# Turning the next pair's edges and adjacency behind y instead of between f and q, with the copies and the degree transfers moved

### What is the reference?

```
deg = sum(adj, -1);  agg = (adj @ x) / max(deg, 1e-6)
x   = layernorm(x + relu(concat([x, agg]) @ W.T))
# hypergraph convolution, used twice (W1 to 512, W2 back to 256)
H   = (adj != 0);  w = adj[:, 0, :]
Dn  = 1 / (H @ w) where > 0;  Be = 1 / sum(H, axis=1)
conv(x, W, b) = Dn * (H @ (Be * (H.T @ (x @ W.T)))) + b
h   = layernorm(relu(conv(x, W1, b1))) * gamma + beta
out = layernorm(x + conv(h, W2, b2) + x)
```

### What was edited?

In each step TensorE turns the edges and then the adjacency of pair c+1 right behind y of pair c; before, it turned the adjacency and then the edges between f and q. ScalarE scales the adjacency between the two copies of y, copies the turned adjacency ahead of the turned x, and scales the turned edges behind the products of the present edges, ahead of the relu. VectorE marks edges and inverts the counts earlier. GpSimd's low part of the adjacency is made one step earlier, and its pick of the hub rows ahead of an inverse root. The degrees lie in DRAM with the graph as the inner index, so that they are stored in pieces of 8 bytes and read in pieces of 1 KB, and their store stands ahead of the output's.

```diff
-        dn_wide = sb("dn_wide", [P, 2, 2, P])
+        dn_wide = sb("dn_wide", [P, 2, P, 2])
-        dn_rows = nc.dram_tensor("dn_rows", [2, 2, P], fp32, kind="Internal").ap()
+        dn_rows = nc.dram_tensor("dn_rows", [2, P, 2], fp32, kind="Internal").ap()
 # SyncE
-                    sp.dma_start(dn_rows[slot].rearrange("g p -> p g"), dn[:, slot]).then_inc(s_dn_row[slot], 16)
+                sp.dma_start(dn_rows[slot], dn[:, slot]).then_inc(s_dn_row[slot], 16)
-                row = dn_rows[slot:slot + 1].to_broadcast([P, 2, P])
+                row = dn_rows[slot:slot + 1].to_broadcast([P, P, 2])
                     spread_dn(i, c + 1)
+                if live(i, c + 2):
+                    store_dn(i, c + 2)
                 if live(i, c - 3):
                     sp.wait_ge(s_out, nth(i, c - 3, 2, 1))
...
-                if live(i, c + 2):
-                    store_dn(i, c + 2)
 # GpSimd
-                if live(i, c):
-                    pool.wait_ge(s_adj_t, nth(i, c))
-                    pool.wait_ge(s_adj_hi, nth(i, c))
-                    slot = c % 2
-                    low_part(adj_t_split[LOW][:, slot], adj_t[:, :], adj_t_split[HIGH][:, slot], s_adj_lo)
+                if is_step(i, c, 0):
+                    low_adj(0, 0)
...
+                if live(i, c + 2) and later(i, c, 1):
+                    pick(i, c + 2)
                 if live(i, c - 3):
                     inverse_root(i, c - 3, rstd2[:, (c - 3) % 2], veps2, s_veps2, s_rstd2)
-                if live(i, c + 2) and later(i, c, 1):
-                    pick(i, c + 2)
+                if live(i, c + 1) and later(i, c, 1):
+                    low_adj(i, c + 1)
 # ScalarE
-                    for g in range(2):
-                        copy_yb(i, c, g)
+                    copy_yb(i, c, 0)
+                    if live(i, c + 1):
+                        scale_adj(i, c + 1)
+                    copy_yb(i, c, 1)
...
                 if live(i, c + 1) and later(i, c, 1):
+                    copy_adj_t(i, c + 1)
                     copy_x_t(i, c + 1)
-                    scale_adj(i, c + 1)
+                    act.wait_ge(s_g_ps, nth(i, c))
+                    scale_edges(i, c + 1)
                 if live(i, c - 1):
                     relu_h(i, c - 1, 0)
                     relu_h(i, c - 1, 1)
                     square_h(0)
                     square_h(1)
-                if live(i, c + 1):
-                    copy_adj_t(i, c + 1)
-                    scale_edges(i, c + 1)
 # VectorE
                     low_yb(i, c, 0)
+                if live(i, c + 2):
+                    mark_edges(i, c + 2)
                 if live(i, c - 2):
...
-                if live(i, c + 2):
-                    mark_edges(i, c + 2)
+                if live(i, c + 1):
+                    invert_counts(i, c + 1)
                 if live(i, c):
                     scale_g(i, c)
...
-                if live(i, c + 1):
-                    invert_counts(i, c + 1)
 # TensorE, turn_adj: the edges first
                 for g in range(2):
-                    nc.tensor.transpose(ps_adj_t[:, g * P:(g + 1) * P], adj_n[:, g], ident[:, :])
-                for g in range(2):
-
-                    last = mm(ps_edges_t[:, g, 0:P + 2], edges[:, c % 2, g], ident_ones[:, :], start=True, stop=True)
+
+                    mm(ps_edges_t[:, g, 0:P + 2], edges[:, c % 2, g], ident_ones[:, :], start=True, stop=True)
+                for g in range(2):
+                    last = nc.tensor.transpose(ps_adj_t[:, g * P:(g + 1) * P], adj_n[:, g], ident[:, :])
 # TensorE, step
                 if live(i, c + 1):
+                    turn_adj(i, c + 1)
                     turn_x(i, c + 1)
...
-                if live(i, c + 1):
-                    turn_adj(i, c + 1)
```

More of the change, by code:

```diff
@@ L328, in store_dn @@
                 sp.wait_ge(s_dn, nth(i, c))
-                with nc.allow_non_contiguous_dma(reason="128 numbers of each graph"):
-                    sp.dma_start(dn_rows[slot].rearrange("g p -> p g"), dn[:, slot]).then_inc(s_dn_row[slot], 16)
+                sp.dma_start(dn_rows[slot], dn[:, slot]).then_inc(s_dn_row[slot], 16)
             def spread_dn(i, c):
@@ L408, in pick, with low_adj @@
                     .then_inc(s_picked, 1)
+            def low_adj(i, c):
+                pool.wait_ge(s_adj_t, nth(i, c))
+                pool.wait_ge(s_adj_hi, nth(i, c))
+                slot = c % 2
+                low_part(adj_t_split[LOW][:, slot], adj_t[:, :], adj_t_split[HIGH][:, slot], s_adj_lo)
             def widen(wide, col):
@@ L447, in step @@
                             .then_inc(s_x1_b2, 1)
+                if is_step(i, c, 0):
+                    low_adj(0, 1)
             pick(0, 0)
@@ L459, in copy_adj_t @@
                 if not later(i, c, FIRST):
-                    nc.scalar.activation(dn_wide[:, c].rearrange("p g e -> p (g e)"), ps_dn, ACT.Copy)\
+                    nc.scalar.activation(dn_wide[:, c].rearrange("p e g -> p g e"), ps_dn.rearrange("p (g e) -> p g e", g=2),
+                                         ACT.Copy)\
                         .then_inc(s_dn_first, 1)
@@ L563, in step @@
                     square_h(1)
-                if live(i, c + 1):
-                    copy_adj_t(i, c + 1)
-                    scale_edges(i, c + 1)
+                if is_step(i, c, 0):
+                    copy_adj_t(0, 1)
+                    scale_edges(0, 1)
                 if live(i, c):
@@ L660, in scale_g @@
                     dve.wait_ge(s_f_ps, nth(i, c - 4, 2, 1))
-                nc.vector.tensor_tensor(g_sb[:, c % 4], ps_g.rearrange("p (g e) -> p g e", g=2), dn_wide[:, c % 2],
-                                        ALU.mult).then_inc(s_g, 1)
+                nc.vector.tensor_tensor(g_sb[:, c % 4], ps_g.rearrange("p (g e) -> p g e", g=2),
+                                        dn_wide[:, c % 2].rearrange("p e g -> p g e"), ALU.mult).then_inc(s_g, 1)
             def invert_counts(i, c):
```

### What did one profiled run look like?

The page is one execution under the profiler, slowest core; times in us unless marked ns, Lnnn a source line. Parts: engine busy times, 40 slices in busy tenths (PEclk is TensorE's granted clock), DMA queues, the critical chain, the costliest instruction groups (busy, mean ns, idle before and its releaser), DMA issues.

```text
span 433.2 us, 10081 instructions
## 1 busy us (share of the span) xinstructions
PE 417.7 (96%) x2995; PEld 386.2 (89%) x2995; DVE 380.0 (88%) x1228; ACT 289.2 (67%) x689; POOL 229.9 (53%) x334
## 2 busy tenths in 40 slices
PE   6899999999999999999999999999999999999992
PEld 3789999899999999999999999999989999999991
DVE  3587888999999999999999999999989999999885
ACT  3665676666776766676767667776756777676572
POOL 1265565466565445656544556555456655544541
PEclk9999999999999999999999999999999999999998
DMA  6535254564365563455677554354855456311102
GB/s 183 156 25 61 32 70 59 82 79 84 68 59 68 81 82 73 83 71 63 64 73 83 85 76 72 70 59 67 81 78 80 77 69 55 55 38 38 38 25 74
DMA packets 47902, 30.70 MB, mean 71 GB/s; under 512 B 10749, under 2 KB 47370, under 8 KB 47882
## 3 DMA queue, kind: packets, MB, share of 16 engines
q1 hardware_dynamic: 46794, 29.28, 46.8%
q10 hardware_dynamic: 1088, 1.18, 0.9%
HBM read 22.03 MB, written 8.42 MB: 70 GB/s over the span
## 4 chain that ended last, share of the span: by engine, by line
PE 83%; DVE 6%; DMA 5%; issue 3%; POOL 1%; ACT 1%; another core or an unknown queue 0%; POOLq 0%; DVEq 0%; ACTq 0%
PE bank L968 40%; PE bank L1065 20%; PE bank L980 6%; PE bank L1043 5%; PE bank L1001 3%; PE bank L940 3%; DMA dn_rows<-dn 2%; PE bank L1079 2%; DMA dn_wide<-dn_rows 2%; PE bank L958 2%; DMA adj_sb<-in_adj_dram 1%; PE bank L884 1%; PE bank L961 1%; PE bank L893 1%; DVE stats L674 1%
## 5 line engine op out<-in xcount | busy, mean ns | idle before, releaser
L394 POOL TENSOR_TENSOR rstd<-veps,minus_half 128x2 f32<-128x2 f32 x64 | 46.8, 731 | 113.8 <-DVE veps L683 113.8
L482 ACT ACTIVATE h<-bank,vec_cols 128x256 f32<-128x256 f32 x128 | 53.7, 470 | 47.6 <-PE bank L968 47.6
L304 POOL TENSOR_TENSOR h_sq<-h_sq 128x256 f32<-128x256 f32 x62 | 45.8, 760 | 47.2 <-ACT h_sq L490 32.1
L1065 PE MATMUL bank<-w2c_high,h_high 128*128 128x258 f32 x256 | 68.4, 293 | 0.2 <-ACT h_high L486 0.2
L1065 PE MATMUL bank<-w2c_low,h_high 128*128 128x258 f32 x256 | 65.3, 282 | 0.0
L688 DVE TENSOR_TENSOR h_low<-h,h_high 128x512 fp32r<-128x512 f32 x64 | 44.4, 693 | 13.9 <-ACT h_high L486 11.0
L968 PE MATMUL bank<-u_t_high,w1t_low 128*128 128x256 f32 x256 | 51.6, 283 | 0.0
L968 PE MATMUL bank<-u_t_low,w1t_high 128*128 128x256 f32 x256 | 51.5, 283 | 0.0
L968 PE MATMUL bank<-u_t_high,w1t_high 128*128 128x256 f32 x256 | 51.4, 282 | 0.0
L1065 PEld LDWEIGHTS bank<-w2c_high,h_high 128*128 128x128 f32 x256 | 48.7, 190 | 0.5 <-DVE q_sb L699 0.4
L1065 PEld LDWEIGHTS bank<-w2c_low,h_high 128*128 128x128 f32 x256 | 48.5, 190 | 0.1
(11 more groups left out here) (116 smaller groups left out, 1117.2 us busy)
## 6 DMA issues: line engine op xcount, KB each, us to landing
x_sb<-in_x_dram SPq DMA_DIRECT2D x32, 256.0 KB
out_dram<-out_sb SPq DMA_DIRECT2D x32, 256.0 KB
adj_sb<-in_adj_dram SPq DMA_DIRECT2D x30, 128.0 KB
hub_sb<-in_adj_dram SPq DMA_DIRECT2D x30, 128.0 KB
dn_wide<-dn_rows SPq DMA_DIRECT2D x30, 128.0 KB, 4.2
w_raw<-in_L_gnn_W_dram ACTq DMA_DIRECT2D x2, 512.0 KB, 3.8
w_raw<-in_L_gnn_W_dram SPq DMA_DIRECT2D x1, 512.0 KB, 4.3
dn_rows<-dn SPq DMA_DIRECT2D x30, 1.0 KB
```

Source lines behind the costliest of these rows:

```text
L304: ops.tensor_tensor(h_sq2[:, b], h_sq[:, 2 * b], h_sq[:, 2 * b + 1], ALU.add).then_inc(s_h_sq2, 1)
L394: nc.gpsimd.tensor_tensor(rstd, veps[:, :], minus_half[:, :], ALU.pow).then_inc(s_rstd, 1)
L482: nc.scalar.activation(h[:, m], z_banks(i, c)[b][:, (m % 2) * 2 * P:(m % 2 + 1) * 2 * P], ACT.Relu, bias=b1_col[:, m:m + 1]).then_inc(s_h, 1)
L1065: last = mm(ps_q[g][:, 0:D + 2], h_split[part][:, m, g, :], w2c[other][:, m, :], start=((part, m, other) == (HIGH, 0, HIGH)), stop=((part, ...
```

### What were the times without the change?

| what | value |
|---|---|
| median of 3 runs | 436.19 us (435.29 to 438.52) |
| the profiled execution's own time | 435.03 us |
| its span | 433.2 us, 10081 instructions |
| TensorE matmul busy | 417.7 us (96%) |
| VectorE busy | 380.0 us (88%) |
| ScalarE busy | 289.2 us (67%) |
| GpSimd busy | 229.9 us (53%) |
| chain that ended last | PE 83%, DVE 6%, DMA 5% |
| of it, by line | store of the degrees (L330) 2%, spread of the degrees (L337) 2% |
| VectorE's wait for the spread degrees (L661) | 0.5 us in all, once |

### What did the forecast say?

The prediction took TensorE to bound the kernel where the change acts: 436.2 us, 0 for the move, -0.5 us for the quicker store, +0.3 us for new waits, gave 436.0 us, range 433.5 to 439.0 us.

### Did it help?

New time over old: 0.9958, so close to no change.

The kernel with the change took 434.6 us (median of 15 runs, 434.06 to 435.42); the kernel before, measured beside it, took 436.6 us (15 runs, 433.54 to 442.22). The ratio is 0.9958, with a 95% interval of 0.9938 to 0.9977: faster by 0.4%. The runs after lie within 1.4 us, those before within 8.7 us. The profiled execution after took 434.13 us.

What follows compares the result with a forecast made beforehand.

Steps and rivals of the forecast that it cites:

- TensorE as the bound, and no gain from moving its work: TensorE, busy for all 50.00 us of the stretch, keeps all its matmuls; moving 0.31 us of a step gains 0 us.
- The quicker store: VectorE's one 0.5 us wait for the spread degrees may go, giving back about 0.5 us in all.
- The two new waits: TensorE waits behind y for adj_n, and for the last sum of squares: 0 to 0.1 us each, 0.3 us over 30 steps.
- the thin margin that matters: Last sum of squares would finish at 202.41, its transpose loads at 202.44: 0.03 us left, costing 0 to 0.1 us a step.
- The strongest way to the other side: Engine handovers overdraw both margins, each of 30 steps loses 0.16 us: 441.0 us; slower by over 1% had chance 0.12.

### Why was the prediction right or wrong?

The measured gain of 2.0 us (436.6 to 434.6 us, 0.9958) is the difference of two effects, and its main cause is the store of the degrees in 128 pieces of 8 bytes instead of 256 of 4. With the new layout of the degrees alone, and no change of order, the kernel took 432.04 and 432.43 us on two chips. Against the 436.6 us of the kernel before in the measurement to be explained that is about 4.4 us of gain, an estimate across sets of runs; beside the kernel before on the same chip the layout alone gained 2.3 us (434.37 to 432.04, 0.9949) and 0.2 us (432.63 to 432.43, 0.9989 with an interval of 0.9976 to 1.0002, no clear gain). The new order of the engines, with the new layout in place, takes 2.5 us back: on one chip the layout alone took 432.43 us and the whole change 434.95 us. Their sum is about -1.9 us, beside the measured -2.0.

The time forecast was 436.0 us within 433.5 to 439.0, with a change of less than 1% as the likeliest. The measured 434.6 us lies in that range, but two terms of the sum were mis-sized, in opposite directions: the store by about 3.9 us (0.5 forecast, 4.4 estimated) and the new waits by about 2.2 us (0.3 forecast, 2.5 measured). That they cancel in part was luck.

- TensorE as the bound, and no gain from moving its work: this held nearly. With the sum of squares shortened, so that nothing stalls, the new order takes 12.47 us a step against 12.49 of the old one's plain steps. TensorE has no idle time inside the loop of the kernel with the layout alone, so what differs is waits, and the time of the step at the jump.
- The quicker store gives back 0.5 us, for the one wait of VectorE for the spread degrees that the profile showed: the step that failed most. It was priced by one execution and one named wait. That execution itself held 2.6 us: set against the new layout alone (span 430.6 us), one of its q came at 34.33 and a later one at 86.14 us, against 34.28 and 84.19, which makes 1.9 us; 0.7 us more went between 311.62 and 349.94 us; the 225.48 us in between are equal in both to 0.01 us. In the first of the two stretches VectorE and ScalarE also stood 0.8 and 1.1 us for the turned adjacency and edges (in brackets the idle time before and what ended it; "remote" is an event that the trace can't assign):

```profile
74.61 0.16 DVE L666 TENSOR_SCALAR counts<-bank 128x2 f32<-128x2 f32 x1 [0.84 <-remote]
74.69 0.38 ACT L457 ACTIVATE adj_t<-bank 128x256 f32<-128x256 f32 x1 [1.08 <-remote]
```

TensorE had issued the turned edges at 71.95 us and had gone on with q, and the store of the degrees was under way: issued at 65.13, it let the spread go at 75.39 us. In the second stretch ScalarE's copy of u and VectorE's sum of the turned squares came 0.8 us late, at 316.23 and 316.51 us, as another such store, issued at 305.16, let its spread go at 316.30. The prediction counted none of these waits; no DMA is named as their releaser.

- How much a store of 256 small pieces disturbs was shown from three sides. The new order with the old layout took 464.43 us, 1.068 of the kernel before. One such store per step, added to the layout alone without any engine waiting for it before the end, raised the time from 432.04 us to 451.35 us (two chips; 1.0399 of the kernel before beside it). And one spread of the degrees that was issued 2.5 us behind such a store took 13.58 us to land, against a median of 4.2.
- The two new waits cost 0.01 us in each of 30 steps, +0.3 us in all: right for the plain steps and wrong for the jump of the loop. Plain steps took 12.50 us after, against 12.49. The step with the jump took 13.00 us, against 12.68 before. The prediction had found the thin margin that matters, the last sum of squares that is ready just as TensorE comes to turn it, but priced it by the overlap alone. That sum is the last wait before TensorE's jump back to the top of the loop. With two additions instead of three (the last quarter of the squares left out) it was ready 0.57 us ahead instead of 0.06, the jump cost nothing, and the time fell from 434.95 to 430.62 us.
- The strongest way to the other side, 0.16 us lost in every step, did not come. A loss did, but at the jumps, and in two later sets of runs it outweighed the gain: the whole change took 1.0033 and 1.0051 of the kernel before there.

The sign of the change thus depends on how slow the kernel before is where it is measured, which fits a varying cost of the small pieces. The kernel before took 436.6, 434.37, 433.37 and 432.63 us in four sets of runs; the whole change took 434.6, 434.93 and 434.95 us wherever it ran.

Two things stay open. How the cost of the small pieces divides, in the kernel before, between late degrees and late starts of engines that wait for TensorE was not separated: with each spread reading an older row, so that it need not wait for its own store, it came behind the next store and the kernel took 437.27 us; and with one more store per step added to the new layout both grew (VectorE waited 8.4 us for the degrees and 9.5 us, behind q, for events that can't be assigned). And why engines that wait for TensorE start late while such a store is under way, no run shows. Instructions fetched late over their own queues are not the reason in the new order with the old layout: four of ScalarE's five late starts on z there fall between 130 and 390 us, where the profile lists no packet of an instruction queue.

### What carries over to other kernels?

A small transfer that nobody waits for long can still cost: count its pieces, not its bytes, and compare the share of time of its queue, not only the waits that name it. When engines wait for an event that the trace can't assign, look at what was in flight between issue and landing. In front of a loop's jump leave the bounding engine work that is already released, as a wait that is just met in the body can stall at the jump; and measure a gain of a few tenths of a per cent on more than one chip.

### What did the runs show of the hardware?

- A store of 128 pieces of 8 bytes let the next transfer go after a median of 4.4 us and one of 256 pieces of 4 bytes after 9.1 us, for the same 1 KB; the queue's share of time fell from 46.8% to 33.2% in the profiled execution of the change, and to 29.3% with the layout alone. The Trainium skill, in "DMA: Bandwidth & Descriptors", section "Why small descriptors are slow (HBM only)", says that each packet carries a fixed overhead beside its bytes. The trace agrees in direction: half the pieces, less than half the time.
- While the store of small pieces was under way, ScalarE and VectorE at times started late on what TensorE had issued, with TensorE running on: from 71.95 to 74.61 us in the kernel before, from 71.63 to 76.12 us in the new order with the old layout. With the store added to the new layout TensorE itself stood too, 1.94 us ahead of 169.41 us for nothing that the profile shows, and ScalarE stood 5.40 us for u, until 170.74. Each of the waits for an event that can't be assigned, in the kernel before (the turned edges), in the new order with the old layout (z), and in the kernels with older rows or with the store added to the new layout (q, the turned squares, u), is for a semaphore that TensorE raises.
- The jump back of the loop cost TensorE 0 us with 0.57 us of lead, 0.13 to 0.17 us in y with 0.35 us, and 0.27 us of standing and 0.25 us in y with 0.06 us. The Trainium skill, in "Runtime: NRT & Kernel Launch", section "Instruction fetch mechanics", says that a taken branch can break the sequential prefetch of instructions and cost a stall, by forcing a fetch by DMA. The trace agrees that a stall sits at the jump and nowhere else in the loop; but the profile of the kernel after lists no packet of an instruction queue from 110 to 370 us, where the stall comes at five jumps, so no fetch is seen behind it.
- The kernel before differed by 0.9% between four sets of runs, the kernel with the layout alone by 0.1% between two, and the whole change by 0.1% between three.
